# LSTM in an audio tower: the output gate 128 wide on the even rows, its turn by one matmul, and x parts moved between steps

### What does this kernel compute?

```python
def step(carry, x_t):
    h, c = carry
    logits = jnp.concatenate([h, c, x_t], axis=-1) @ W_sel.T + b_sel
    onehot = jax.nn.one_hot(jnp.argmax(logits, axis=-1), Sx, dtype=x_t.dtype)
    g_all = jnp.einsum('bi,sgi->bsg', x_t, W_ih) + jnp.einsum('bh,sgh->bsg', h, W_hh) + b_ih + b_hh
    g = jnp.einsum('bsg,bs->bg', g_all, onehot)
    i, f, g, o = jnp.split(g, 4, axis=-1)
    c_new = sigmoid(f) * c + sigmoid(i) * jnp.tanh(g)
    h_new = sigmoid(o) * jnp.tanh(c_new)
```

### What was edited?

The output gate is laid out 128 wide: its weights for all 128 channels stand once per module, and its state part and x part are 4 matmuls of 128 columns instead of 8 of 64. Only the even rows of its PSUM bank are meant; the odd rows hold values that the turn does not pick. The tanh of o is 128 wide. Its turn is one matmul with a 128x128 stationary operand instead of two with 128x64. In `prepare`, the first step of a group has the three bias matmuls alone; the x parts are in the other three steps. The tensors of the weights keep their size (520 columns per module), laid out flat; those of the bias grow from 260 to 324 columns.

```diff
 
 HF = C // 2
 IG, LOGITS, LF = slice(0, 2 * HF), slice(2 * HF, 2 * HF + S), slice(2 * HF, 3 * HF + S)
-F, O, FO = slice(2 * HF + S, 3 * HF + S), slice(3 * HF + S, 4 * HF + S), slice(2 * HF + S, 4 * HF + S)
-GATES = 4 * HF + S
+F, O = slice(2 * HF + S, 3 * HF + S), slice(3 * HF + S, 3 * HF + S + C)
+GATES = 3 * HF + S + C
+HALF_W = 3 * HF + S
+W_O = slice(2 * HALF_W, 2 * HALF_W + C)
+
+
+def half_cols(cols, half):
+    return slice(cols.start + HALF_W * half, cols.stop + HALF_W * half)
+
 
 LEAD = 2.0 ** 64
...
 
 
         R = S * 2
-        wx, wh = sb("wx", [C, S, 2, GATES]), sb("wh", [C, S, 2, GATES])
+        wx, wh = sb("wx", [C, S, W_O.stop]), sb("wh", [C, S, W_O.stop])
         bi, bh = sb("bi", [BROWS, GATES]), sb("bh", [BROWS, GATES])
         br = sb("br", [BROWS, GATES])
         bq = [sb(f"bq{i}", [BROWS, GATES], bf16) for i in range(2)]
...
             place = sb("place", [BROWS, C], bf16, on=p)
             ob = [sb(f"ob{i}", [C, SPAN, B], on=p) for i in range(2)]
 
-            tig, tf, to = sb("tig", [C, 2 * HF], on=p), sb("tf", [C, HF], on=p), sb("to", [C, HF], on=p)
+            tig, tf, to = sb("tig", [C, 2 * HF], on=p), sb("tf", [C, HF], on=p), sb("to", [C, C], on=p)
             tc = sb("tc", [C, B], on=p)
             uu, vv, c2 = sb("uu", [C, HF], on=p), sb("vv", [C, HF], on=p), sb("c2", [C, HF], on=p)
             over, behind = sb("over", [C, S], on=p), sb("behind", [C, 1], on=p)
...
                 return g_lf[t // GROUP % 2][:, at:at + B]
 
             def chosen_o(t):
-                return g_o[t // GROUP % 2][:, HF + B * (t % GROUP):HF + B * (t % GROUP + 1)]
+                return g_o[t // GROUP % 2][:, C + B * (t % GROUP):C + B * (t % GROUP + 1)]
 
             @block.sync
             def _(sp):
...
                 def x_part(bank, cols, k, half):
                     at = WIN * k + 1 - half
                     for s in range(S):
-                        nc.tensor.matmul(bank[32 * s:32 * s + WIN, 0:cols.stop - cols.start], xz[:, at:at + WIN], wx[:, s, half, cols],
+                        nc.tensor.matmul(bank[32 * s:32 * s + WIN, 0:cols.stop - cols.start], xz[:, at:at + WIN], wx[:, s, half_cols(cols, half)],
                                          start=False, stop=False, skip_group_check=True)
 
+
+                def x_part_o(bank, k):
+                    at = WIN * k + 1
+                    for s in range(S):
+                        nc.tensor.matmul(bank[32 * s:32 * s + WIN, 0:C], xz[:, at:at + WIN], wx[:, s, W_O],
+                                         start=False, stop=False, skip_group_check=True)
 
                 def prepare(k, stage):
                     ig, lf, o = g_ig[k % 2], g_lf[k % 2], g_o[k % 2]
...
                         bias_part(ig, IG)
                         bias_part(lf, LF)
                         bias_part(o, O)
+                    if stage == 1:
                         x_part(ig, IG, k, 0)
-                    if stage == 1:
-                        x_part(ig, IG, k, 1)
                         x_part(lf, LF, k, 0)
                     if stage == 2:
+                        x_part(ig, IG, k, 1)
                         x_part(lf, LF, k, 1)
-                        x_part(o, O, k, 0)
                     if stage == 3:
-                        x_part(o, O, k, 1)
+                        x_part_o(o, k)
 
 
                 def state_part(bank, t, cols):
...
                     for half in range(2):
                         at = WIN * (t // GROUP) + 1 - half
                         for s in range(S):
-                            last = nc.tensor.matmul(bank[32 * s:32 * s + m, 0:n], hs[:, at:at + m], wh[:, s, half, cols],
+                            last = nc.tensor.matmul(bank[32 * s:32 * s + m, 0:n], hs[:, at:at + m], wh[:, s, half_cols(cols, half)],
                                                     start=False, stop=True, skip_group_check=True)
+                    return last
+
+                def state_part_o(bank, t):
+                    at, m = WIN * (t // GROUP) + 1, ROW * (t % GROUP + 1)
+                    for s in range(S):
+                        last = nc.tensor.matmul(bank[32 * s:32 * s + m, 0:C], hs[:, at:at + m], wh[:, s, W_O],
+                                                start=False, stop=True, skip_group_check=True)
                     return last
 
                 def c_logits(t):
...
                         pe.wait_ge(s_h, t)
                         state_part(lf, t, LF).then_inc(s_f, 1)
                         state_part(ig, t, IG).then_inc(s_ig, 1)
-                        state_part(o, t, O).then_inc(s_o, 1)
+                        state_part_o(o, t).then_inc(s_o, 1)
                     else:
                         nc.tensor.matmul(cr[:, 0:HF], hs[:, 0:C], hs[:, 0:HF], start=True, stop=True).then_inc(s_ig, 1)
                     if k + 1 < GROUPS:
...
                     turn(chosen_c(t), uu, which).then_inc(s_hc, 1)
 
                     pe.wait_ge(s_to, t + 1)
-                    turn(chosen_o(t), to, which).then_inc(s_hin, 1)
+                    nc.tensor.matmul(chosen_o(t), to[:, :], which[:, 0:ROW:2], start=False, stop=True, skip_group_check=True).then_inc(s_hin, 1)
                     if t + 1 < T:
                         if t:
...
 
                     if t:
                         act.wait_ge(s_o, t)
-                    nc.scalar.activation(to[:, :], o[:, 0:HF], ACT.Tanh).then_inc(s_to, 1)
+                    nc.scalar.activation(to[:, :], o[:, 0:C], ACT.Tanh).then_inc(s_to, 1)
 
                     act.wait_ge(s_hc, t + 1)
                     nc.scalar.activation(tc[:, :], chosen_c(t), ACT.Tanh).then_inc(s_hin, 1)
```

More of the change, by code:

```diff
@@ L125, in set_up_lstm @@
                 w, which = ((wx, 2), (wh, 0))[part]
-                for cols in (slice(0, HF), FO):
-                    nc.vector.tensor_scalar(w[:, s, half, cols], w[:, s, half, cols], 0.5, None, ALU.mult).then_inc(s_sc, 1)
-                nc.vector.tensor_scalar(w[:, s, half, LOGITS], w_sel[:, which, :], w_sel[:, which, s:s + 1], LEAD,
+                for cols in (half_cols(slice(0, HF), half), slice(F.start + HALF_W * half, (HALF_W, W_O.stop)[half])):
+                    nc.vector.tensor_scalar(w[:, s, cols], w[:, s, cols], 0.5, None, ALU.mult).then_inc(s_sc, 1)
+                nc.vector.tensor_scalar(w[:, s, half_cols(LOGITS, half)], w_sel[:, which, :], w_sel[:, which, s:s + 1], LEAD,
                                         ALU.subtract, ALU.mult).then_inc(s_sc, 1)
@@ L140, in set_up_lstm @@
                 if i == 2:
-                    nc.vector.tensor_scalar(bi[:, FO], bi[:, FO], 0.5, None, ALU.mult).then_inc(s_bz, 1)
+                    nc.vector.tensor_scalar(bi[:, F.start:], bi[:, F.start:], 0.5, None, ALU.mult).then_inc(s_bz, 1)
                 if i == 3:
@@ L194, in _ @@
                 for to, source in ((wx, w_ih), (wh, w_hh)):
-                    sp.dma_start(to[:, :, :, :], source).then_inc(s_w, 16)
+                    sp.dma_start(to[:, :, :], source).then_inc(s_w, 16)
                 for to, source in ((bi, b_ih), (bh, b_hh)):
@@ L1183, in lstm_gates @@
     def lstm_gates(w):
-        g = w.reshape((S, 4, 2, HF) + w.shape[2:])[:, gates].swapaxes(1, 2).reshape((S, 2, 4 * HF) + w.shape[2:])
-        return np.concatenate([g[:, :, 0:2 * HF], np.zeros_like(g[:, :, 0:S]), g[:, :, 2 * HF:]], 2)
+        g = w.reshape((S, 4, 2, HF) + w.shape[2:])[:, gates]
+        halves = [np.concatenate([g[:, 0, i], g[:, 1, i], np.zeros_like(g[:, 0, i, 0:S]), g[:, 2, i]], 1) for i in range(2)]
+        return halves, g[:, 3].reshape((S, C) + w.shape[2:])
     def lstm_w(w):
-        return lstm_gates(w).transpose(3, 0, 1, 2)
+        halves, o = lstm_gates(w)
+        return np.concatenate(halves + [o], 1).transpose(2, 0, 1)
     def on_part_rows(a):
@@ L1198, in lstm_b @@
     def lstm_b(b):
-        return on_part_rows(lstm_gates(b).reshape(2 * S, GATES))
+        halves, o = lstm_gates(b)
+        return on_part_rows(np.stack([np.concatenate([halves[0], o], 1), np.concatenate([halves[1], np.zeros_like(o)], 1)], 1).reshape(2 * S, GATES))
     tok = a["L0_tok_W"].T
```

### What did one profiled run look like?

How to read it: one execution, slowest core, us unless ns; L and a number is a source line. 1 busy time by engine, 2 the same in 40 slices (tenths; PEclk the granted TensorE clock), 3 DMA queues, 4 the chain that set the end, 5 groups by cost and what they waited for, 6 DMA issues and landing times.

```text
span 1522.5 us, 94866 instructions; the slowest of 8 cores (1499.0 to 1522.5 us)
## 1 busy us (share of the span) xinstructions
PE 1453.7 (95%) x43278; PEld 1175.6 (77%) x43284; DVE 634.0 (42%) x2783; ACT 689.8 (45%) x3750; POOL 66.8 (4%) x172
## 2 busy tenths in 40 slices
PE   7989999999999999999999999999999999999998
PEld 3345666788888888888888888888888888888887
DVE  1247775343334334333333333333433333333333
ACT  2255777444444444444444444444444444444444
POOL 4022121000000000000000000000000000000000
PEclk9999999999999999999999999999999999999999
DMA  9224330000000000000000000000000000000000
GB/s 219 79 32 50 43 42 2 2 5 6 5 6 5 6 5 6 5 6 4 5 6 5 6 5 6 4 6 4 6 5 6 5 6 5 6 5 6 5 6 5
DMA packets 13580, 24.47 MB, mean 16 GB/s; under 512 B 2284, under 2 KB 10620, under 8 KB 12924
## 3 DMA queue, kind: packets, MB, share of 16 engines
q1 hardware_dynamic: 13180, 18.40, 6.6%
HBM read 11.29 MB, written 1.02 MB: 8 GB/s over the span
## 4 chain that ended last, share of the span: by engine, by line
issue 75%; PE 5%; POOL 1%; DVE 0%; ACT 0%; POOLq 0%; DVEq 0%
PE g_ig L1025 1%; PE g_lf L1038 1%; PE cr L1087 1%; POOL ob L981 1%; PE g_lf L1025 1%; PE g_o L1025 1%; PE g_lf L1032 0%; PE g_ig L999 0%; PE g_o L1038 0%; PE fill L988 0%; PE g_o L999 0%; PE g_lf L999 0%; PE g_ig L992 0%; ACT tig L1102 0%; DVE uu L1136 0%
## 5 line engine op out<-in xcount | busy, mean ns | idle before, releaser
L1025 PE MATMUL g_ig<-wh,hs 128*16 128x128 f32 (+3 forms) x7920 | 321.9, 274 | 2.0 <-issue 1.7
L1125 DVE TENSOR_SCALAR sel<-kc,behind 128x32 f32<-128x32 f32 x495 | 119.6, 242 | 439.9 <-ACT over L1098 439.9
L1098 ACT ACTIVATE over<-g_lf 128x4 f32<-128x4 f32 x495 | 86.3, 174 | 360.0 <-PE g_lf L1025 360.0
L1025 PE MATMUL g_o<-wh,hs 128*16 128x64 f32 (+3 forms) x7920 | 222.9, 220 | 12.2 <-issue 11.5
L1025 PE MATMUL g_lf<-wh,hs 128*16 128x68 f32 (+3 forms) x7920 | 218.0, 225 | 1.3 <-issue 1.0
L1087 PE MATMUL cr<-c,sel 128*128 128x64 f32 x988 | 215.9, 300 | 0.7 <-issue 0.7
L1109 ACT ACTIVATE tc<-g_lf 128x4 f32<-128x4 f32 x496 | 85.9, 173 | 276.4 <-PE g_lf L1038 276.4
L1025 PEld LDWEIGHTS g_ig<-wh,hs 128*16 128x16 f32 (+3 forms) x7920 | 203.4, 100 | 8.4 <-issue 6.9
L1025 PEld LDWEIGHTS g_o<-wh,hs 128*16 128x16 f32 (+3 forms) x7920 | 181.4, 100 | 20.7 <-issue 19.1
L1144 DVE SCALAR_TENSOR_TENSOR hs<-g_o,tc 128x4 f32<-128x4 f32 x496 | 80.8, 163 | 236.5 <-ACT tc L1109 227.2
L1038 PEld LDWEIGHTS g_lf<-sel,vv 128*64 128x64 f32 x1980 | 104.5, 135 | 79.4 <-issue 28.1
(11 more groups left out here) (157 smaller groups left out, 1982.2 us busy)
## 6 DMA issues: line engine op xcount, KB each, us to landing
X<-x_dram SPq DMA_DIRECT2D x31, 250.0 KB, 11.2
q_stack<-parts SPq DMA_DIRECT2D x24, 124.0 KB, 5.0
k_stack<-parts SPq DMA_DIRECT2D x24, 124.0 KB, 6.5
wx<-w_ih_dram SPq DMA_DIRECT2D x1, 1040.0 KB
wh<-w_hh_dram SPq DMA_DIRECT2D x1, 1040.0 KB
out_dram<-ob SPq DMA_DIRECT2D x15, 64.0 KB, 1.7
kc<-consts_dram SPq DMA_DIRECT2D x1, 338.0 KB, 18.2
aw<-attn_w_dram SPq DMA_DIRECT2D x1, 256.0 KB, 18.0
```

Source lines behind the costliest of these rows:

```text
L1025: last = nc.tensor.matmul(bank[32 * s:32 * s + m, 0:n], hs[:, at:at + m], wh[:, s, half, cols], start=False, stop=True, skip_group_check=True)
L1098: nc.scalar.activation(over[:, :], lf[:, 0:S], ACT.Relu, accum_out=behind[:, :]).then_inc(s_m, 1)
L1125: nc.vector.tensor_scalar(sel[tt][:, :].rearrange("p (s w) -> p s w", s=S)[:, :, ROW * nxt:ROW * (nxt + 1)], const(K_PICK)[:, ROW * tt:ROW ...
```

### What were the times without the change?

| What | Value |
|---|---|
| profiled execution | 1524.23 us, span of the slowest core 1522.5 us |
| spans of the 8 cores | 1499.0 to 1522.5 us |
| granted TensorE clock, by core | 0.988 to 0.998 |
| TensorE matmul busy | 1453.7 us (95%), 43278 records |
| VectorE, ScalarE busy | 634.0 us (42%), 689.8 us (45%) |
| h written (line 1144) between 600 and 1400 us | 321 times, 2.48 us per step on average |
| weight load of cr, 128x128 f32 | mean 188 ns of one record |
| weight load of a turn, 128x64 f32 | mean 135 to 138 ns of one record |
| tanh of ig (128 wide), tanh of o (64 wide) | mean 279 ns, 225 ns |

### Faster or slower?

The kernel now needs 2.9% less time.

| | before | after |
|---|---|---|
| median | 1532.01 us (1528.55 to 1572.61) | 1487.09 us (1486.46 to 1507.21) |
| ratio after / before | | 0.9709, 95% interval 0.9674 to 0.9745 |
| spans of the cores in the profile | 1499.0 to 1522.5 us | 1476.8 to 1487.7 us |
| TensorE matmul records | 43278 | 37340 |
| `q8 instruction` packets (the fetching of instructions) | 340 | 294 |

On core 5 a step takes 0.089 us less between 600 and 1400 us; over 495 steps that would be 44 us, and the medians are 45 us apart. The two profiled executions are only 35 us apart (1524.23 and 1489.55 us); in them the whole loop of core 5, from the first h to the last, went from 1228.0 to 1188.2 us, and the first h came at 289.6 and 290.9 us, so the setup ahead of the loop has no part in the gain.

The account below looks back on a forecast made before the run. The serial loop of 495 LSTM steps was taken to bound the kernel. Terms of -35 - 8 + 50 = +7 us, put at +4 for stalls hidden by TensorE's added room, gave 1534 us, range 1508 to 1554 us.

Parts of the forecast that it names:

- The stalls: TensorE's issue stalls in the step loop: about 14% fewer instructions gain 14% of 57 us, 8 us.
- The 0.10 us drain of the wide o turn: At the 128 wide o turn: its load waits for a drain, cr starts 0.10 us later per step, costing 50 us.
- The gain from the crowded first step: A group's first step falls to 2.29 us, 0.21 us less, its second by 0.07 us; 35 us gained.
- a full-width load that costs nothing: Case at the o turn: were the full-width load free, the kernel would take 1490 us; no chance given.
- The strongest rival: From a follow-up's forecast: stalls hang on the old 64 wide output gate; mean near 2.47 us, ratio 0.99 to 1.01.

### Why was the prediction wrong?

**Main cause of the outcome.** The kernel before was bound by how fast TensorE's instructions arrive, on average one block of 254 matmul and weight-load records every 3.8 us. It needed a block every 3.59 us. The change takes 6 matmuls per step away (165 records down to 141), so that a block lasts 4.29 us and the supply keeps up. Mean steps went from 2.477 to 2.388 us although undisturbed ones (the shortest twentieth at each place in a group) rose from 2.33 to 2.39 us. The number that shows it: with as many small matmuls added to the changed kernel as the change had removed, undisturbed steps stayed at 2.39 us and the time was back at 1534.69 us, 0.9994 of the kernel before (0.9951 to 1.0037). The trace of the kernel before says the same: of 461 pauses of TensorE of more than 0.35 us, 459 end 1.1 to 1.6 us after a packet of instructions has landed, and after the change 4 such pauses are left.

**The stalls: the step that failed.** The prediction took 57 us of issue stalls (gaps in which TensorE waited for nothing that the profile shows) in the kernel before, and counted 14% of that, 8 us, as gained by 14% fewer instructions. The total was somewhat low: (2.477 - 2.334) us x 495 = 71 us, since the rows that the 2.37 us of an undisturbed step were read from held small stalls themselves. The rule was wrong. The stalls are not a charge per instruction but the gap between the pace of the steps and a cap on supply, so all 71 us went once the need fell below the cap. This one term was short by 63 us, more than the whole miss (1534 forecast, 1487 measured).

**The 0.10 us drain of the wide o turn: right.** Forecast was that a turn over all 128 columns must wait for the half-width uu turn to drain, 0.10 us in each step, 50 us. With the o turn as two half-width matmuls again and all else as changed, undisturbed steps fell from 2.39 to 2.28 us (by 0.102 us, 50 us in all) and the time was 1448.51 us, 0.9426 of the kernel before; the changed kernel is at 0.9709. The change would have brought twice as much with the turn left in two halves. A full-width load that follows a half-width turn starts 0.07 us before the last matmul of that turn ends: before the change this is the load of cr, after it the load of the o turn. The Trainium skill, page "TensorEngine Tiling (Array Packing)", section "Key Properties", says that changing the tiling mode drains TensorE; the rows agree.

**The gain from the crowded first step: right for the first step, wrong for the second, and without worth by itself.** Forecast were 35 us from a first step of 2.29 us instead of 2.50 and a second 0.07 us shorter. Undisturbed steps of before are 2.47, 2.28, 2.29 and 2.30 us from a group's first step to its fourth; with the x matmuls moved to the later steps and no wide turn they are 2.27, 2.28, 2.29 and 2.30 us. The first step gave 0.20 us, as forecast, 25 us in all, and the second nothing: the 2.41 us read for it was one step with a small stall ahead of its turns, which started 0.12 us later than in most such steps. But with the x matmuls moved alone, and the output gate as before, the kernel took 1538.25 us, 1.0004 of before (0.9965 to 1.0043): under the cap, a shorter step only makes longer stalls.

**The account, per step:** undisturbed -0.05 (x matmuls moved) + 0.10 (drain) = +0.05 us, stalls -0.14 us; together -0.09 us x 495 = -44 us, where the medians are 45 us apart (the two profiled executions 35 us).

**Where luck came in.** The prediction also named 1490 us, for a full-width load that costs nothing (its own terms give 1530 - 35 - 8 = 1487). The time of 1487.09 us meets that by chance: the load cost its full 0.10 us per step, and the stalls, 63 us more than counted, outweighed it.

**The strongest rival, that the stalls belonged to the old form of the output gate, falls too.** With that form kept, the x parts left out and one wide matmul in their place, there were 143 records per step, and steps took 2.319 us on average against 2.477 us, where undisturbed ones take 2.28. And the same cap shows from the other side, if weakly: two idle ScalarE instructions made undisturbed steps 0.09 us longer, which is 43 us, and the one execution at comparable clocks was 10 us longer, with 323 steps in 800 us as before.

**What stays open:** why a block takes about 3.8 us. No run varied the fetching itself. In the kernel before a packet is under way for 0.90 to 1.37 us (nine in ten, core 5), so the transfer fills only a part of that time. And 3.8 us is an average: from one packet to the next it is 3.4 to 4.4 us (nine in ten again). Nor need it be the same everywhere: on another chip the kernel before took 1504.83 us at like granted clocks, against 1532.01, 1535.57 and 1537.87 us in the other comparisons, and no trace shows where those 30 us went.

### What carries over to other kernels?

When gaps under "issue" are spread over all lines of an engine with very short instructions, count its instructions per step and set them against the packets of the instruction queue, and look whether the gaps end at a fixed time after a packet: if blocks arrive at one pace whatever the work between them is, the kernel is bound by supply, and fewer, wider instructions are worth all of the stalls while shorter waits are worth nothing. Judge a change to such a kernel by the undisturbed step and by the mean step apart, since the two can move in opposite directions, as here. Keep matmuls of one width next to each other: one matmul saved by a wider one cost 0.10 us per step in a drain here.

### What did the runs show of the hardware?

- **A cap on the supply of TensorE's instructions.** Four kernels that differ in layout, order and pace (undisturbed steps of 2.29 to 2.42 us) all got 209 to 213 blocks of 16.4 KB in 800 us on core 5, and 459 of 461 long pauses of TensorE before the change ended 1.1 to 1.6 us after such a block had landed. The Trainium skill, page "Runtime: NRT & Kernel Launch", section "Instruction fetch mechanics", states 16 KiB blocks of 256 instructions, the next one fetched while the current one runs; the 254 records per block agree. It also calls the cost of crossing a block mostly hidden; here 0.14 us per step, 71 us in all, was not.
- **The clock needs the work that seemed spare.** Without the x parts of the loop the granted clock fell from 1.00 (2.4 GHz) at 300 to 310 us to 0.50 (1.2 GHz, the lower of the two levels) from 316 us on, and the kernel took 2000.69 us, 1.325 of before. With one bf16 matmul of 512 columns of zeros in their place in three of four steps it stayed at 0.996 to 0.998 in the profiled execution. In the 40 us in which it fell (300 to 340 us, 0.67 on average), TensorE shows as 38.22 us busy, so the busy share of the profile gave no warning.
